# One eviction of a projection on ScalarE, both of its parts made on GpSimd, and preparation beats at the end of a step

### What does this kernel compute?

```python
def psa(f, qw, qb, kw, kb, vw, vb, ow, ob):        # f: [B, N, C], 4 heads of 32
    k = int(N * 0.6)
    Q, K, V = (f @ qw + qb), (f @ kw + kb), (f @ vw + vb)      # split into heads
    scores = einsum('bhnd,bhmd->bhnm', Q, K) / sqrt(d)
    _, idx = top_k(scores.mean(axis=2), k)                     # keys kept, per head
    aw = softmax(take(scores, idx))
    return (aw @ take(V, idx)).reshape(B, N, C) @ ow + ob
...
for si, sc in enumerate((4, 2, 1)):
    for li in range(3):
        f = psa(f, ...)
```

### Which lines change?

ScalarE evicts each projection once, to `stage`. GpSimd copies it to the float16 high part and then subtracts for the low part. The copy of the gathered high keys to a second place in `K` goes from ScalarE to GpSimd. The key bias is added by one matmul over all 512 columns ahead of the projection (with zeros at the values) instead of one behind each tile's. The beats are set to odd half steps, so that on PE each stands behind the scores of its step, and ScalarE takes a beat one step later than before.

```diff
-        due += [("beat", h, begin + k * (end - begin) // BEATS) for k in range(BEATS)]
+        due += [("beat", h, (begin + k * (end - begin) // BEATS) // 2 * 2 + 1) for k in range(BEATS)]
...
-        key_b_parts = sb("key_b_parts", [3, LAYERS * 128], BF16)
+        key_b_parts = sb("key_b_parts", [3, LAYERS * HEADS, 2, DH], BF16)
...
 # GpSimd
-                        pool.wait_ge(high_ready, n + 1)
+                        pool.wait_ge(staged, n + 1)
...
-                        pool.tensor_tensor(tiles[:, :, 2 * DH:],
-                                           stage[0:s.P, n % 2, :].rearrange("p (g o) -> p g o", o=2 * DH),
-                                           tiles[:, :, 0:2 * DH], ALU.subtract).then_inc(low_ready, 1)
+                        pool.tensor_copy(tiles[:, :, 0:2 * DH], whole)
+                        pool.drain()
+                        pool.tensor_tensor(tiles[:, :, 2 * DH:], whole, tiles[:, :, 0:2 * DH],
+                                           ALU.subtract).then_inc(low_ready, 1)
...
+                        pool.tensor_copy(q_high[:, at:at + s.QC], stage[:, n % 2, 0:s.QC])
+                        pool.drain()
                         pool.tensor_tensor(q_low[:, at:at + s.QC], stage[:, n % 2, 0:s.QC], q_high[:, at:at + s.QC],
                                            ALU.subtract).then_inc(low_ready, 1)
...
+                                pool.drain()
+                                pool.tensor_copy(K[s.index][DH:2 * DH, h % B, hd, :], K[s.index][0:DH, h % B, hd, :])
                                 pool.drain()
                                 pool.memset(K[s.index][3 * DH:3 * DH + 2, h % B, hd, :], SHIFT_UNIT).then_inc(aug_ready, 1)
...
 # ScalarE
                         act.activation(stage[0:s.P, n % 2, :], ps[0:s.P, WIDE_BANK, :], ACT.Copy,
-                                       scale=factors[0:s.P, b, 1:2])
-                        act.activation(by_head(kv_tiles(s, t, 2))[:, :, 0:2 * DH],
-                                       ps[0:s.P, WIDE_BANK, :].rearrange("p (g o) -> p g o", o=2 * DH),
-                                       ACT.Copy, scale=factors[0:s.P, b, 1:2]).then_inc(high_ready, 1)
+                                       scale=factors[0:s.P, b, 1:2]).then_inc(staged, 1)
...
-                        act.activation(q_high[:, at:at + s.QC], ps[:, WIDE_BANK, 0:s.QC], ACT.Identity,
-                                       scale=factors[:, b, 0:1], bias=factors[:, b, 4:5]).then_inc(high_ready, 1)
...
-                                act.activation(K[s.index][DH:2 * DH, b, hd, :], K[s.index][0:DH, b, hd, :], ACT.Copy
-                                               ).then_inc(copies_made, 1)
...
-                while beats and beats[0][2] < 2 * step:
+                while beats and beats[0][2] < 2 * step - 2:
                     next(upcoming[beats.pop(0)[1]])
...
 # TensorE
-                    pe.wait_ge(high_ready, n)
+                    pe.wait_ge(staged, n)
...
+                    row = key_b_parts[:].rearrange("k (l h) o e -> k l (h o e)", l=LAYERS)[:, li, :]
+                    by_columns(ps[0:s.P, WIDE_BANK, :].rearrange("p (j n) -> p j n", j=2), ones_bf[0:3, 0:s.P],
+                               bc(row, [3, 2, 256], 1), start=True, stop=False)
                     for j in range(2):
-                        o = ps[0:s.P, WIDE_BANK, 256 * j:256 * j + 256]
-                        by_columns(o, f[s.index][:, b, (t + j) * s.P:(t + j + 1) * s.P], kv_w[:, li, :],
-                                   start=True, stop=False)
-                        mm = by_columns(o.rearrange("p (h e) -> p h e", h=HEADS)[:, :, 0:DH], ones_bf[0:3, 0:s.P],
-                                        key_b_parts[:, li * 128:(li + 1) * 128].rearrange("p (h e) -> p h e", h=HEADS),
-                                        start=False, stop=True)
+                        mm = by_columns(ps[0:s.P, WIDE_BANK, 256 * j:256 * j + 256],
+                                        f[s.index][:, b, (t + j) * s.P:(t + j + 1) * s.P], kv_w[:, li, :],
+                                        start=False, stop=j == 1)
...
-                    pe.wait_ge(copies_made, (h + 1) * len(GATHERS))
```

More of the change, by code:

```diff
@@ L432, in build @@
         factors_ready = sem("factors_ready")
-        proj_full, high_ready, low_ready = sem("proj_full"), sem("high_ready"), sem("low_ready")
+        proj_full, staged, low_ready = sem("proj_full"), sem("staged"), sem("low_ready")
         one_hot_ready, one_hot_used = sem("one_hot_ready"), sem("one_hot_used")
         gather_kept, values_full = sem("gather_kept"), sem("values_full")
-        copies_made, aug_ready = sem("copies_made"), sem("aug_ready")
+        aug_ready = sem("aug_ready")
         inverted = sem("inverted")
@@ L591, in _ @@
             pool.drain()
-            pool.tensor_tensor(key_b_parts[:], key_b_part[:, 0], key_b_part[:, 1], ALU.add)
+            pool.memset(key_b_parts[:], 0.0)
             pool.drain()
-            pool.tensor_tensor(key_b_parts[:], key_b_parts[:], key_b_part[:, 2], ALU.add)
+            key_parts = [key_b_part[:, k].rearrange("k (g e) -> k g e", e=DH) for k in range(3)]
+            pool.tensor_tensor(key_b_parts[:, :, 0, :], key_parts[0], key_parts[1], ALU.add)
+            pool.drain()
+            pool.tensor_tensor(key_b_parts[:, :, 0, :], key_b_parts[:, :, 0, :], key_parts[2], ALU.add)
             pool.drain()
@@ L604, in prep @@
                         s, t = KV_ITEMS[i]
-                        pool.wait_ge(high_ready, n + 1)
-                        tiles = by_head(kv_tiles(s, t, min(2, s.NT - t)))
-                        pool.tensor_tensor(tiles[:, :, 2 * DH:],
-                                           stage[0:s.P, n % 2, :].rearrange("p (g o) -> p g o", o=2 * DH),
-                                           tiles[:, :, 0:2 * DH], ALU.subtract).then_inc(low_ready, 1)
+                        pool.wait_ge(staged, n + 1)
+                        tiles = by_head(kv_tiles(s, t, 2))
+                        whole = stage[0:s.P, n % 2, :].rearrange("p (g o) -> p g o", o=2 * DH)
+                        pool.tensor_copy(tiles[:, :, 0:2 * DH], whole)
+                        pool.drain()
+                        pool.tensor_tensor(tiles[:, :, 2 * DH:], whole, tiles[:, :, 0:2 * DH],
+                                           ALU.subtract).then_inc(low_ready, 1)
                     elif len(KV_ITEMS) <= i < ITEMS:
                         s, c = Q_ITEMS[i - len(KV_ITEMS)]
-                        pool.wait_ge(high_ready, n + 1)
+                        pool.wait_ge(staged, n + 1)
                         at = token(s, h % B, c)
+                        pool.tensor_copy(q_high[:, at:at + s.QC], stage[:, n % 2, 0:s.QC])
+                        pool.drain()
                         pool.tensor_tensor(q_low[:, at:at + s.QC], stage[:, n % 2, 0:s.QC], q_high[:, at:at + s.QC],
@@ L683, in prep @@
                         act.activation(stage[0:s.P, n % 2, :], ps[0:s.P, WIDE_BANK, :], ACT.Copy,
-                                       scale=factors[0:s.P, b, 1:2])
-                        act.activation(by_head(kv_tiles(s, t, 2))[:, :, 0:2 * DH],
-                                       ps[0:s.P, WIDE_BANK, :].rearrange("p (g o) -> p g o", o=2 * DH),
-                                       ACT.Copy, scale=factors[0:s.P, b, 1:2]).then_inc(high_ready, 1)
+                                       scale=factors[0:s.P, b, 1:2]).then_inc(staged, 1)
                     elif len(KV_ITEMS) <= i < ITEMS:
                         s, c = Q_ITEMS[i - len(KV_ITEMS)]
-                        at = token(s, b, c)
                         act.activation(stage[:, n % 2, 0:s.QC], ps[:, WIDE_BANK, 0:s.QC], ACT.Identity,
-                                       scale=factors[:, b, 0:1], bias=factors[:, b, 4:5])
-                        act.activation(q_high[:, at:at + s.QC], ps[:, WIDE_BANK, 0:s.QC], ACT.Identity,
-                                       scale=factors[:, b, 0:1], bias=factors[:, b, 4:5]).then_inc(high_ready, 1)
+                                       scale=factors[:, b, 0:1], bias=factors[:, b, 4:5]).then_inc(staged, 1)
                     if k >= GATHER_BEAT:
```

### What did one profiled run look like?

One profiled execution on the slowest core, in us unless ns is written; L12 is line 12 of the kernel. 1 busy time (PEld: TensorE's weight loads), 2 busy tenths in 40 slices (PEclk: granted clock), 3 DMA queues, 4 the chain that ended last, 5 costly groups with the idle time before them and its releaser, 6 DMA issues.

```text
span 2713.1 us, 95769 instructions; the slowest of 8 cores (2699.0 to 2713.1 us)
## 1 busy us (share of the span) xinstructions
PE 2337.1 (86%) x41400; PEld 1283.0 (47%) x41400; DVE 1893.2 (70%) x4966; ACT 1348.2 (50%) x2350; POOL 312.9 (12%) x383
## 2 busy tenths in 40 slices
PE   1777889999899898899988999989999997579799
PEld 0343445444454454544545445454445553223488
DVE  7467568875688765787757887468878862664764
ACT  0223455674556755556555567465677770202122
POOL 1111110001200102000021000210000000014100
PEclk9557999998999989999999999899999998789899
DMA  2000000000000000000000000000000002200132
GB/s 74 1 10 5 9 7 9 8 11 12 7 8 9 8 16 7 6 8 8 15 6 10 8 8 13 7 10 5 9 14 14 12 6 67 45 1 2 44 103 64
DMA packets 65160, 46.66 MB, mean 17 GB/s; under 512 B 31223, under 2 KB 59386, under 8 KB 64186
## 3 DMA queue, kind: packets, MB, share of 16 engines
q1 hardware_dynamic: 62722, 38.91, 5.6%
q10 hardware_dynamic: 2016, 1.62, 0.2%
HBM read 25.93 MB, written 0.29 MB: 10 GB/s over the span
## 4 chain that ended last, share of the span: by engine, by line
PE 63%; DVE 14%; ACT 11%; issue 7%; DVEq 3%; DMA 1%; POOLq 1%; SPq 1%; ACTq 0%; POOL 0%
PE ps L1087 16%; PE ps L842 14%; PE ps L1038 8%; PE ps L1070 7%; ACT probs L742 6%; PE ps L994 5%; PE ps L1308 5%; DVE max_parts L1629 4%; PE ps L935 3%; DVE one_hot L1605 2%; PE ps L896 2%; PE ps L1091 1%; ACT K L712 1%; ACT kv_big L685 1%; POOLq L658 1%
## 5 line engine op out<-in xcount | busy, mean ns | idle before, releaser
L742 ACT ACTIVATE probs<-ps,factors 128x512 f32<-128x512 f32 (+4 forms) x1308 | 864.7, 676 | 463.3 <-PE ps L1070 449.0
L1629 DVE TENSOR_REDUCE max_parts<-ps 128x1 f32<-128x512 f32 (+3 forms) x1488 | 856.7, 606 | 304.4 <-PE ps L1038 291.1
L1087 PE MATMUL ps<-probs,V 128*32 128x256 f32 (+2 forms) x5232 | 807.4, 387 | 132.4 <-ACT probs L742 123.9
L1091 PE MATMUL ps<-probs,ones 128*32 128x256 f32 (+2 forms) x5232 | 817.6, 388 | 0.0
L1038 PE MATMUL ps<-K,q_stack 96*32 96x512 f16 (+3 forms) x5760 | 565.1, 365 | 38.7 <-DVE max_parts L1629 27.2
L1070 PE MATMUL ps<-q_stack,K 98*32 98x256 f16 (+2 forms) x10368 | 539.3, 275 | 3.6 <-DMA q_stack<-shift 3.6
L1070 PEld LDWEIGHTS ps<-q_stack,K 98*32 98x32 f16 x10368 | 290.8, 98 | 226.4 <-issue 38.9
L1087 PEld LDWEIGHTS ps<-probs,V 128*32 128x32 f32 (+1 forms) x5232 | 251.8, 111 | 302.1 <-ACT probs L742 242.7
L1605 DVE TENSOR_SCALAR one_hot<-places,place 128x512 f16<-128x512 f16 (+9 forms) x1008 | 266.8, 335 | 1.0 <-PE ps L994 0.3
L1038 PEld LDWEIGHTS ps<-K,q_stack 96*32 96x32 f16 x5760 | 168.4, 97 | 201.1 <-DVE max_parts L1629 116.2
L1091 PEld LDWEIGHTS ps<-probs,ones 128*32 128x32 f32 (+1 forms) x5232 | 255.2, 110 | 0.0
(11 more groups left out here) (284 smaller groups left out, 2490.3 us busy)
## 6 DMA issues: line engine op xcount, KB each, us to landing
q_stack<-q_high SPq DMA_DIRECT2D x432, 16.0 KB, 1.8
filt<-in_phi SPq DMA_DIRECT2D x64, 108.0 KB, 2.6
m_in<-in_m_plus SPq DMA_DIRECT2D x16, 256.0 KB, 2.8
m_in<-in_m_minus SPq DMA_DIRECT2D x16, 256.0 KB, 3.0
q_stack<-q_low SPq DMA_DIRECT2D x216, 16.0 KB, 1.8
x<-in_x SPq DMA_DIRECT2D x2, 1152.0 KB, 10.5
q_stack<-q_high SPq DMA_DIRECT2D x144, 12.0 KB, 1.8
up_w<-in_up SPq DMA_DIRECT2D x1, 2304.0 KB
```

Source lines behind the costliest of these rows:

```text
L742: act.activation(probs[0:rows, slot, :, 0:s.QC], ps[0:rows, SCORES + slot, 0:2 * s.QC].rearrange("p (j n) -> p j n", j=2), ACT.Exp, scale= ...
L1087: pe.matmul(ps[DH * j:DH * (j + 1), SUMS + pair, 0:s.QC], V[s.index][0:rows, b, kt, hd * DH:(hd + 1) * DH], probs[0:rows, slot, j, 0:s.QC] ...
L1091: mm = pe.matmul(ps[64 + DH * j:64 + DH * (j + 1), SUMS + pair, 0:s.QC], ones[0:rows, 0:DH], probs[0:rows, slot, j, 0:s.QC], start=kt == 0 ...
L1629: free(dve.tensor_reduce(max_parts[0:s.P, place_, hd * s.QT + qt, k:k + 1], bank()[0:s.P, 0:size], AX, ALU.max))
```

### How fast was the old version?

| | before |
|---|---|
| runs, us | 2776.84, 2720.83, 2711.91 |
| profiled execution, us | 2714.89 (span 2713.1, slowest core) |
| busy, share of the span | PE 86%, DVE 70%, ACT 50%, POOL 12% |
| chain that ended last | PE 63%, DVE 14%, ACT 11% (`probs` L742 6%, `K` L712 1%, `kv_big` L685 1%) |
| ACT `stage` L683, 128x512 | 688 ns each |
| ACT `kv_big` L685, 128x512 | 681 ns each |
| ACT `q_high` L693, 128x256 | 556 ns each |
| ACT `K` L712, 32x1408 | 1376 ns each, x24 |
| POOL `kv_big` L607, 128x512 | 1171 ns each |
| POOL `q_low` L614, 128x256 | 669 ns each |

### Faster or slower?

The edit saved 3.9% of the run time.

The changed kernel took 0.9613 of the time before, with a 95% interval of 0.9545 to 0.9681: about 105 us of 2716 less. Its executions were 2610.77, 2611.57, 2682.38 and 2685.25 us, beside 2711.91 and 2720.83 of the kernel before. All ratios and medians from here on leave out executions like the two longest, in which four or all eight cores had a mean granted clock of 0.88 and not 0.93; the profile after is of the 2685.25.

A forecast was written before the change was run, and what follows sets the result against it. The prediction took TensorE (PE) to bound the attention stage; 50 us from idle shares, 8 from second-eviction waits and 10 to 15 from the bias pass made about 70 us saved, giving 2644 us, between 2595 and 2700.

The forecast's parts named there:

- TensorE bounds the attention stage: Attention stage, five of six preparations beside it: PE busy 362.83 of 400 us, its most named wait 123.9 us for exponentials.
- The change cuts the wait twice: At the beats: one eviction saves 681 ns per key/value item, 556 per query item; beats behind scores free exponentials from projections.
- Closing the gap of idle shares: Attention with beats, 300 to 2000 us: PE idle falls from 9.3% towards 5.2%, at most 70 us saved, 50 taken.
- The waits for the second eviction in the first preparation: Mainly first preparation: waits of the 6.1 us kind for ScalarE's second eviction mostly go, saving 8 us.
- One bias pass: PE's 1.50 us item: one pass of 512 columns replaces two groups of four short ones, a guessed 10 to 15 us.
- The work added on GpSimd: GpSimd, 12% busy: a copy per item and 72 key copies, about 190 us in all; nothing waits for it at once.
- the rival: VectorE's search and maxima slowed by GpSimd's doubled traffic, PE waiting for them: 2730 us; no chance of its own given.

### Why the time fell by 4%, and where the prediction was right and wrong

The main cause is that TensorE no longer waits for ScalarE's exponentials at the preparation's beats. Before, a beat could stand ahead of the next scores on TensorE, and ScalarE evicted its projection twice ahead of the next exponential; TensorE then waited 123.9 us in 179 waits. After the change it waits 5.9 us in the profile of the changed kernel, which ran in part at a lower clock, and 9.0 us in that of a kernel which differs only in its bias matmuls. That this wait was the cost is shown by two kernels that take it away in different ways. With nothing but the two lines on the order of the beats, the kernel took 0.9551 of the time before (0.9526 to 0.9577), the wait was 10.7 us in 35 waits, and ScalarE did as much work as ever. With all but those lines it took 0.9638 (0.9615 to 0.966), with a wait of 38.3 us. The whole change took 0.9613, not the sum of the two: both remove the same wait.

Point by point:

- *TensorE bounds the attention stage, and the wait for the exponentials is what stands in it.* Right: with the order of the beats alone that wait fell by 113 us, and the time by 122 us. The share of ScalarE in the chain that ended last fell from 11 to 4% with the whole change but its one bias pass; TensorE's stayed at 63%, and VectorE's rose from 14 to 23%.
- *The change cuts the wait twice, by one eviction less and by the order of the beat.* Right that both cut it, but the first adds nothing to the second. With the order in place, one eviction less (and its cast on GpSimd) gave 0.9572 (0.9545 to 0.9598), not to be told from the order alone at 0.9551.
- *Closing the gap of idle shares, 9.3% beside 5.2%, is worth at most 70 us, taken as 50.* This is the step of the sum that was mis-sized, and the order alone shows it. The gap did close: TensorE is idle 5.1% from 800 to 1200 us. But the kernel is 122 us faster. Its profiled execution is 120.1 us shorter, of which 80.5 us is idle time of TensorE (2713.1 less 2337.1 busy, against 2593.0 less 2297.5) and 39.6 us is *busy* time, for the same 41,400 matmuls. A part of the busy time is the clock's. On two cores with a granted clock of 0.97 from the first exponential to the last, TensorE is busy 1789.1 us before and 1754.9 us with the new order, 34 us less. The rest has this cause: a stop costs more than the idle time shown. In an unbroken row the next group of matmuls starts 0.22 us behind the one before, though each is shown with 0.39 us, and at a stop that tail overlaps nothing. At the beat near 1048 us of the kernel before, the groups start 0.92 us apart, so 0.70 us are lost where the row shows 0.53 us of idle. The hidden 0.17 us, in the 144 waits for exponentials that the new order removes, make an estimated 24 us of the 34; the other 10 are not accounted for. The Trainium skill says the same on the page TensorE: Matmul & The Clock Gate, under Step-by-step: what each phase is for: the drain of one matmul overlaps the fill of the next, and only an isolated one pays for it. The trace agrees, with 0.39 and 0.22 us.
- *The waits for the second eviction in the first preparation, 8 us.* Close: with the order in place, one eviction less let the attention start at 253.2 us and not at 259.7, 6.5 us. But the whole execution was not shorter for it.
- *One bias pass saves 10 to 15 us.* Borne out as far as the clock is held equal. An item is 0.25 us shorter on TensorE, 19 us over 78 items. Between cores with a granted clock of 0.930 to 0.932 the kernel with the old bias matmuls took 14.5 us more (2614.4 against 2599.9). By the ratios alone it is not settled: 0.9637 (0.9602 to 0.9671) with the old matmuls, and 0.9613 (0.9545 to 0.9681) with the one pass.
- *The work added on GpSimd, about 190 us, costs nothing, except in the rival where it slows VectorE's search and maxima.* Wrong in the sum. The work came to 133 us, and its key copies did slow VectorE, but in another place than the rival had it, and far less than its 2730 us: the maxima took 683 ns as before. With the gathered keys copied on GpSimd, VectorE's one-hot comparisons took 299 us and not 267, and the kernel 0.9634 (0.962 to 0.9647) of the time before, against 0.9551 without the copy and with the same beats: 22 us lost. So the key copies take back about a fifth of what the order gains. The casts of the projections do not run beside the comparisons, and with them and one eviction less the kernel was neither faster nor slower; what eats up the eviction saved is not shown.

Two errors of opposite sign, the stops priced too low and GpSimd priced at nothing, left the measured time inside the predicted range: 2611 us, 33 us below the predicted 2644. That is luck in part: without the loss of about 20 us to the key copies it would have been an estimated 2590 us, outside the range from 2595 on.

On the contention the Trainium skill, in SBUF — State Buffer, section Who interferes with whom, has VectorE and GpSimd share one pair of ports as an exclusive lock: an operation in a mode with two ports, as `tensor_scalar` can be, and a GpSimd instruction exclude each other, and whichever issued first holds the pair for its whole length. The trace agrees: of four comparisons beside a GpSimd copy of 1.45 us and a memset of 1.27 us, two took 1.45 and 1.46 us, where six more of the same stretch, with no GpSimd instruction beside them for their whole length, took 0.28 to 0.34 us. That it is this lock and nothing else was not isolated here.

### What carries over to other kernels?

When one engine's queue mixes a tight loop with side work, look first at where the side work stands in every queue: in this kernel it belonged behind the instruction that feeds the loop, on the producer and on the consumer alike. One half of that order alone (TensorE's, without ScalarE's) gave 0.9735, worse than none beside the other changes at 0.9638. Once the wait was gone, taking more work off the engine that had been waited for gained nothing, and the engine that took it over had a price: move work to GpSimd at times when VectorE runs nothing that it slows, and measure it. Price a removed stop of TensorE by the distance from start to start, not by the idle time beside it. And compare two kernels on cores of the same granted clock as well: a difference of 14.5 us from the bias matmuls was hidden in the ratios and shows there.

### What did the runs show of the hardware that was not expected?

GpSimd's instructions are slowed in turn. Its copy of 32x1408 float16 takes 1.45 us at most in the attention stage and up to 2.84 us in the first gather, where the comparisons follow each other on VectorE without a gap. The memset of 2x1408, which writes only two partitions, takes 1.27 us in the attention and up to 2.86 us in the first gather of the kernel before, which has no copy there. The busy time that the profile gives TensorE depends on how the work is ordered: 1789.1 and 1754.9 us for the same matmuls of the attention, on two cores at a granted clock of 0.97. And within one execution the granted clock differs from core to core, and the time with it: in one of the changed kernel 2609.8 us at 0.927 and 2592.9 us at 0.934.
